# Order of the semaphore waits in a scan, and the clip of one state variable moved from GpSimd to VectorE

**Profiler page.** The page is one execution under the profiler, slowest core; times in us unless marked ns, Lnnn a source line. Parts: engine busy times, 40 slices in busy tenths (PEclk is TensorE's granted clock), DMA queues, the critical chain, the costliest instruction groups (busy, mean ns, idle before and its releaser), DMA issues.

```text
span 752.2 us, 41925 instructions; the slowest of 8 cores (747.4 to 752.2 us)
## 1 busy us (share of the span) xinstructions
PE 608.8 (81%) x15947; PEld 526.6 (70%) x15947; DVE 588.6 (78%) x3793; ACT 294.4 (39%) x1638; POOL 365.9 (49%) x1557
## 2 busy tenths in 40 slices
PE   5766895578989889888888889999998888988733
PEld 1333474467888788787787888888888877887621
DVE  3887675888888888887787788877777888887645
ACT  2333512334645335534343344443334433433221
POOL 2344257555555555555555555545545555552030
PEclk9655755555555555555555555555555555555555
DMA  7920000000000000000000000000000000000000
GB/s 184 303 76 2 1 1 1 3 3 5 5 4 5 4 4 5 4 5 4 4 5 5 4 4 4 5 3 5 4 5 5 4 5 4 4 3 12 2 1 7
DMA packets 5038, 13.48 MB, mean 18 GB/s; under 512 B 1116, under 2 KB 2468, under 8 KB 4708
## 3 DMA queue, kind: packets, MB, share of 16 engines
q1 hardware_dynamic: 4836, 10.80, 5.0%
HBM read 10.53 MB, written 0.26 MB: 14 GB/s over the span
## 4 chain that ended last, share of the span: by engine, by line
DVE 37%; PE 30%; issue 9%; ACT 5%; POOL 1%; DVEq 1%; POOLq 0%
PE s_ps L1291 12%; PE s_ps L1310 7%; DVE r_rec L1509 7%; DVE r_rec L1501 5%; DVE r_rec L1493 5%; DVE r_th_mid L1487 4%; ACT r_th L1186 4%; PE s_ps L1380 2%; DVE r_rec L1520 2%; DVE c_e L1554 2%; DVE r_rec L1513 2%; PE s_ps L1930 2%; PE s_ps L1281 1%; PE s_ps L1419 1%; DVE c_n_in L1544 1%
## 5 line engine op out<-in xcount | busy, mean ns | idle before, releaser
L1291 PE MATMUL s_ps<-r_th,w_c_mid 128*128 128x2 bf16 x2048 | 178.1, 171 | 64.0 <-ACT r_th L1186 62.2
L1186 ACT ACTIVATE r_th<-r_rec 128x4 f32<-128x4 f32 x512 | 105.9, 207 | 267.9 <-DVE r_rec L1509 259.4
L1291 PEld LDWEIGHTS s_ps<-r_th,w_c_mid 128*128 128x128 bf16 x2048 | 136.7, 105 | 92.8 <-ACT r_th L1186 88.7
L1291 PE MATMUL s_ps<-r_th,w_c_hi 128*128 128x2 bf16 x2048 | 166.9, 165 | 0.0
L1129 POOL TENSOR_TENSOR r_scaled<-r_coef,r_rec 128x8 f32<-128x8 f32 x512 | 104.0, 203 | 108.9 <-DVE r_rec L1501 96.9
L1310 PE MATMUL s_ps<-hidden,w_hh_hi 128*128 128x2 bf16 x1536 | 145.6, 165 | 3.0 <-DVE hidden L1526 2.9
L1142 POOL TENSOR_TENSOR r_rec<-r_scaled,r_rec 128x8 f32<-128x8 f32 x512 | 108.4, 212 | 75.9 <-DVE r_rec L1509 27.0
L1310 PE MATMUL s_ps<-hidden,w_hh_mid 128*128 128x2 bf16 x1536 | 145.3, 165 | 0.0
L1291 PEld LDWEIGHTS s_ps<-r_th,w_c_hi 128*128 128x128 bf16 x2048 | 142.4, 108 | 0.2
L1310 PE MATMUL s_ps<-c_h_mid,w_hh_hi 128*128 128x2 bf16 x1536 | 134.6, 165 | 0.0
L1291 PE MATMUL s_ps<-r_th_mid,w_c_hi 128*128 128x2 bf16 x2048 | 126.8, 166 | 1.4 <-DVE r_th_mid L1487 0.8
(11 more groups left out here) (336 smaller groups left out, 1575.3 us busy)
## 6 DMA issues: line engine op xcount, KB each, us to landing
l_w<-in_w_gate_up SPq DMA_DIRECT2D x1, 1408.0 KB, 20.2
g_w_f<-in_gate_w SPq DMA_DIRECT2D x1, 768.0 KB, 8.6
g_w_f<-in_up_w SPq DMA_DIRECT2D x1, 768.0 KB, 10.2
g_w_f<-in_down_w SPq DMA_DIRECT2D x1, 768.0 KB, 12.2
g_ih<-in_w_ih SPq DMA_DIRECT2D x1, 768.0 KB, 13.2
c_w<-in_w_hh SPq DMA_DIRECT2D x1, 768.0 KB, 15.3
l_qkv<-in_w_qkv SPq DMA_DIRECT2D x1, 768.0 KB, 22.1
l_w<-in_w_down SPq DMA_DIRECT2D x1, 704.0 KB, 21.6
```

The source lines that it names most:

```text
L1186: nc.scalar.activation(th[:], q, ACT.Tanh).then_inc(tanh_ready, 1)
L1291: return nc.tensor.matmul(out[:, n * B:(n + 1) * B], w[:, m, n * P:(n + 1) * P], x[:, m], start=False, stop=True, skip_group_check=True)
```

**Old kernel.**

| what | value |
|---|---|
| time, median of 3 | 751.95 us |
| span of the profiled execution (core 3, slowest of 8) | 752.2 us |
| spans of the 8 cores | 747.4 to 752.2 us |
| busy PE / DVE / ACT / POOL | 608.8 / 588.6 / 294.4 / 365.9 us |
| chain that ended last | DVE 37%, PE 30%, issue 9%, ACT 5%, POOL 1% |
| `state` (L1509), 512 times | 83.1 us busy, from 129.0 to 685.5 us |
| idle of VectorE before `state`, put down to the coupling matmuls (L1291) | 13.7 us |
| idle of VectorE before `sums` (L1501), put down to GpSimd's terms (L1142) | 1.9 us |

**Task.**

```python
def _derivative(q, p, drive, coupling, bias):
    i_couple = jnp.tanh(q) @ coupling.T
    dq = q - q ** 3 / 3.0 - p + drive + i_couple + bias
    dp = EPSILON * (q + ALPHA - BETA * p)
    return (dq, dp)
def _rk4_step(q, p, drive, coupling, bias):
    dq1, dp1 = _derivative(q, p, drive, coupling, bias)
    dq2, dp2 = _derivative(q + 0.5 * DT * dq1, p + 0.5 * DT * dp1, drive, coupling, bias)
    dq3, dp3 = _derivative(q + 0.5 * DT * dq2, p + 0.5 * DT * dp2, drive, coupling, bias)
    dq4, dp4 = _derivative(q + DT * dq3, p + DT * dp3, drive, coupling, bias)
    q_next = q + DT / 6.0 * (dq1 + 2 * dq2 + 2 * dq3 + dq4)
    p_next = p + DT / 6.0 * (dp1 + 2 * dp2 + 2 * dp3 + dp4)
    q_next = jnp.clip(q_next, -CLAMP, CLAMP)
    p_next = jnp.clip(p_next, -CLAMP, CLAMP)
    return (q_next, p_next)
...
def cell(h, x):                    # the GRU
    ...
    h_new = (1.0 - z) * n + z * h
```

**Change tried.** In `state`, stages 1 to 3 wait for the matmuls (`field_ready`) first and for the sums second; stage 0 keeps the old order. Other pairs of waits are turned round in the same way: GpSimd's second operation of a stage, the fill of the drive on TensorE, `third` and `update` on VectorE. The clip of h is taken out of GpSimd's stage 3 and issued by VectorE behind `sums` of stage 3, ahead of the GRU's `update` and of `state`.

```diff
 # GpSimd, osc(t, i)
                 TT(scaled[:], coef[:, i], h_i, ALU.mult).then_inc(scaled_ready, 1)
-                pool.wait_ge(scaled_ready, 4 * t + i + 1)
-
                 if i == 0:
+                    pool.wait_ge(scaled_ready, 4 * t + 1)
                     if t > 0:
                         pool.wait_ge(clipped, t)
...
                 else:
-                    pool.wait_ge(state_ready, 4 * t + i)
                     if i == 3:
                         pool.wait_ge(third_ready, t + 1)
+                    pool.wait_ge(state_ready, 4 * t + i)
+                    pool.wait_ge(scaled_ready, 4 * t + i + 1)
...
-                if i == 3:
-                    pool.wait_ge(sum_ready, 4 * t + 4)
-                    TS(rec[:, row(t + 1), q_at(0) + 1, :], rec[:, row(t), LAST + 1, :], KAPPA * (CLAMP + SHIFT),
-                       -KAPPA * (CLAMP - SHIFT), ALU.min, ALU.max).then_inc(h_clipped, 1)
 # TensorE, fill(group)
-                pe.wait_ge(drive_ready, 4 * (group * FILL_STEPS // DRIVE_STEPS) + 4)
                 if group > 0:
                     pe.wait_ge(state_ready, 4 * FILL_STEPS * group)
+                pe.wait_ge(drive_ready, 4 * (group * FILL_STEPS // DRIVE_STEPS) + 4)
 # VectorE
             def state(t, i):
 
-                dve.wait_ge(sum_ready, 4 * t + i + 1)
+                if i == 0:
+                    dve.wait_ge(sum_ready, 4 * t + i + 1)
                 dve.wait_ge(field_ready, 4 * t + i + 1)
+                if i > 0:
+                    dve.wait_ge(sum_ready, 4 * t + i + 1)
...
+            def clipped_h(t):
+
+                dve.wait_ge(sum_ready, 4 * t + 4)
+                TS(rec[:, row(t + 1), q_at(0) + 1, :], rec[:, row(t), LAST + 1, :], KAPPA * (CLAMP + SHIFT),
+                   -KAPPA * (CLAMP - SHIFT), ALU.min, ALU.max).then_inc(h_clipped, 1)
+
             def third(t):
 
+                dve.wait_ge(state_ready, 4 * t + 2)
                 dve.wait_ge(run_third_ready, t + 1)
-                dve.wait_ge(state_ready, 4 * t + 2)
...
             def update(t):
+                dve.wait_ge(t_z_ready, t + 1)
                 dve.wait_ge(diff_ready, t + 1)
-                dve.wait_ge(t_z_ready, t + 1)
...
                         cubic(now, i)
                         sums(now, i)
+                        if i == 3:
+                            clipped_h(now)
                     if t >= 0:
                         after(t, i)
```

**Forecast.** The prediction took the scan as a loop of latencies, about 1.05 us a stage. Gain 0.12 minus loss 0.06 gave 0.06 us a step, 7.7 us over 128 steps, cut to 6.5: 745.5 us, between 737 and 757.

**Effect.** Run time stayed within half a per cent, down by 0.19%.

The kernel after takes 750.66 us against 751.96 us before, medians of 20 runs each: a ratio of 0.9981 (95% interval 0.9975 to 0.9988), so 1.3 us faster. I had forecast 745.5 us.

What follows compares the result with a forecast made beforehand.

Steps and rivals of the forecast that it cites:

- The mechanism, that the order of the waits sets the hop from the matmuls to `state`: Stage 1 `state` starts 0.11 us after its last matmul, the GRU's reset 0.03; the 0.08 difference was put down to wait order.
- The size of the gain, 0.12 us a step for stages 1 and 2: `state` of stages 1 and 2 gains most of 0.08 us each, stage 2 soon held by its sums: together perhaps 0.12.
- The clip's cost of up to 0.06 us a step: End of stage 3: clip, then `update`, delay `state` from 402.91 to 402.93 or 402.97 us, losing 0.02 to 0.06 us.
- Stage 0 hardly changes, an earlier h is off the path: Stage 0: VectorE idles only 1.9 us in all for GpSimd's terms, so an earlier h gains hardly anything.
- TensorE keeps a part of the gain, 7.7 us cut to 6.5: Stages carrying the gated and last layers' matmuls: TensorE, 30% of the chain, keeps part, so 6.5 us gained, not 7.7.
- The slower outcome named beside it, the clip's 7.7 us with no gain from the order: Hop takes 0.11 us in any order; clip's 0.06 us a step remains: about 759.6 us; slower by over 0.2%: chance 0.19.

**Why the prediction was wrong.**

I had forecast 745.5 us, 6.5 us faster; measured were 750.66 us against 751.96 us, 1.3 us faster. The main cause of the small outcome is that the new order of the waits, with the clip in place, gained 0.065 us a step in stages 1 and 2, where I had forecast 0.12, and the clip of h, put ahead of `state` on VectorE, cost stage 3 0.067 us, near the 0.06 forecast: the two cancel. The runs of the parts show each by itself. With the waits of `state` alone in the new order the kernel took 742.56 us against 752.28 us, 9.7 us less; with all waits turned and the clip of h left on GpSimd 742.87 us; with the clip alone moved to VectorE it took 758.39 us, 6.1 us more. The clip took back 7.8 of the 9.4 us that all the waits bring. That the kernel came out faster at all rests on stage 0, shorter by 0.016 us by the mean and by 0.002 by the median; nothing in the forecast held that, so the right direction is in part luck.

- **The mechanism, that the order of the waits sets the hop from the matmuls to `state`: right.** Of the two waits of `state` the one written last stands as an instruction of its own in VectorE's queue; it takes 0.02 us and `state` starts about 0.04 us later. With the two waits of stage 0 turned so that the late one, for the sums, stood last, the kernel slowed from 752.28 to 758.35 us, and stage 0's median rose from 1.046 to 1.110 us. The Trainium skill's page "Perfetto Trace Analysis", section "Identifying Dependency Chains", says that instructions which wait on multiple engines may have event-semaphore instructions inserted ahead of them; the trace agrees, with separate waits of 0.02 us on VectorE's queue ahead of `state`, and adds which wait that is and what it costs.
- **The size of the gain, 0.12 us a step for stages 1 and 2: this step failed.** They gained 0.046 + 0.019 = 0.065 us by the mean (0.047 + 0.034 by the median). I took 0.03 us for the new hop, and so 0.08 us off the old one of 0.11, from the GRU's reset: it starts 0.03 us after its own matmuls, whose wait is written first, and its other wait is long over by then. The other wait of `state` is for the sums, and they end only about 0.04 us ahead of the matmuls. Turned to the last place, that wait became the separate one, and `state` now starts 0.104 us after the sums in both stages and 0.06 after the matmuls, down from 0.108 (medians). So the hop could shorten by 0.05 us, not by 0.08. The rows of the kernel before held this: sums ending at 400.67 and `state` at 400.82 in stage 1 leave 0.15 - 0.10 = 0.05 us. Stage 2 kept less than its hop gained, because its sums came later, as the forecast had said: the GRU's reset, which starts 0.038 us after TensorE's matmuls for it in either kernel, now starts 0.299 us after `state` of stage 1 (0.251 before); `third` and the rest of the tanh stand behind it in VectorE's queue, and the sums start at 0.741 (0.728 before; all medians over steps and cores). This is read from the traces; no run took the reset away.
- **The clip's cost of up to 0.06 us a step: right as a comparison with before.** Stage 3 grew by 0.067 us by the mean, and a chain of sums, clip, `update`, `state` stands in the trace, 0.39 us from the start of the sums to that of `state` where it had been 0.31. The clip waits for the sums and holds `update` behind them with it, as forecast. But against what the new order gives by itself the clip costs stage 3 more: with all waits turned and the clip on GpSimd stage 3 falls from 1.046 to 0.997 us by the median, with the clip on VectorE it stands at 1.112.
- **Stage 0 hardly changes, an earlier h is off the path: right for the kernel as changed (1.046 to 1.044 by the median), wrong as a rule.** I had read it from VectorE's idle time for GpSimd's terms, 1.9 us in all. But already in the kernel before the sums of stage 0 start 0.104 us after those terms end and 0.038 after the cube ends, so the two were level. With the waits of `state` alone turned, stage 0 rose to 1.077 us by the median, since the terms that wait for GpSimd's clip then came last. The clip on VectorE removes that, and so gave back a part of its own cost: by the means stage 3 loses 1.141 - 1.028 = 0.113 us to it and stage 0 regains 1.129 - 1.079 = 0.050.
- **TensorE keeps a part of the gain, 7.7 us cut to 6.5: not shown.** Stage 1 gained as much by the mean as by the median (0.046 and 0.047 us), stage 2 less (0.019 and 0.034), and no run tells how much of that is TensorE's.
- **The slower outcome named beside it, the clip's 7.7 us with no gain from the order, did not come,** though its price for the clip alone was near the 6.1 us measured.

The sum with the measured terms: 0.046 + 0.019 - 0.067 + 0.016 = 0.014 us a step, 1.8 us in 128 steps, for a scan that shortened by 1.8 us; the kernel shortened by 1.3.

What stays open: of the 512 stages on one core about 65 are longer than the median by 0.15 us or more, before (64) as after (66), nearly all the same ones on every core. They move between the stages (stage 2 has 26 for 20, stage 0 14 for 20), which is why means and medians differ, and with them most of stage 0's 0.016 us. In some the chain runs through TensorE's matmuls of other layers ahead of the coupling ones (0.73 us of them in stage 1 of step 91 of the kernel after). In about a third VectorE is idle with nothing in the trace to wait for, and these gaps keep to places: in all six kernels and on all 8 cores, every such gap of over 0.3 us in the scan (11 a core before, 10 after) stands ahead of an instruction whose number in VectorE's stream, its separate waits counted, leaves the same remainder on division by 128. So instructions added to VectorE's stream shift the gaps into other operations and stages. What VectorE does in them no run shows. Nor was the clip of h tried on VectorE behind `update` or behind `state`.

**What to carry to other kernels.**

Of two waits ahead of an operation on VectorE, write first the one that is satisfied last, and price the turn by both producers: in these kernels the operation then started at the later of the direct hop from the late one (0.03 to 0.04 us) and about 0.10 us after the other, so where the two ended 0.04 us apart the turn brought 0.05 us, not the 0.08 between the two hops. A small operation that waits for a producer, put between it and the critical operation on the same engine, delays what stands behind it in the queue as well: here a clip of 128x4 took `update` with it and cost `state` 0.07 us against the old order and 0.11 against the new one. A place behind the critical operation would be the one to try. After a change has shortened one stage, read again which engine's line comes last in the stages that it left alone. And where a gain of hundredths of a microsecond a step shows in the mean and not in the median, look at the few long steps before it is called an effect of the change.

**What the runs showed of the hardware.**

- A separate wait on VectorE's queue takes 0.02 us, and the operation behind it starts 0.04 us later; from the end of a producer on VectorE to an operation behind such a wait 0.104 us passed, against 0.034 to 0.039 us where the wait was the operation's own (medians).
- In one chain of short operations on VectorE (sums, clip, `update`, `state`) they start 0.21, 0.08 and 0.10 us apart (404.02, 404.23, 404.31, 404.41), though each lasts 0.16 to 0.17 us: the clip, which needs the sums, comes 0.04 us after their end, while `update`, which does not need the clip, starts 0.08 us behind it, about half its duration.
- Idle gaps of over 0.3 us on VectorE that no wait explains stood, in all six kernels, only at places 128 instructions apart, or a multiple of that, in its stream (11 a core in the kernel before, 0.37 to 0.41 us each on the core looked at).
